# Energies as three fp32r matmuls in four PSUM banks, with the low parts of q and k made by VectorE

## What was changed

Energies become three fp32r matmuls each (high x high, low x high, high x low). ScalarE writes the high parts of q and k, VectorE subtracts them from the biased projection to make the low parts (`project_lo`). The four energy tiles of a batch have a bank each: the fourth is GB, the bank of the gate, so gate and ranks get waits. The context has two buffers; the second one and the low parts of q and k lie in places of experts 2 and 3, which are therefore loaded later, after the last energies. The first context comes in two pieces with the projection's loop turned round. The first batch's sums, positions and ranks change their place in the order, and the epsilon of the norms is added by a tensor_tensor with a constant tile.

```diff
...
         with ExitStack() as stage_w:
-            w_front = stage_w.enter_context(nc.sbuf_tensor("w_front", [P, E // 2, NC, HID], F32))
+            w_front = stage_w.enter_context(nc.sbuf_tensor("w_front", [P, 2, NC, HID], F32))
+            ctxb_sb = stage_w.enter_context(nc.sbuf_tensor("ctxb_sb", [P, CC, L], F32))
+            qkl_sb = stage_w.enter_context(nc.sbuf_tensor("qkl_sb", [P, 2, L], F32R))
             sw13_sb = stage_w.enter_context(nc.sbuf_tensor("sw13_sb", [P, NC, 2 * HID], F32))
...
             ctx_sb = early("ctx_sb", [P, CC, L])
-            qk_sb = early("qk_sb", [P, 2, L])
+            qkh_sb = early("qkh_sb", [P, 2, L], F32R)
             xth_sb, xtl_sb, pth_sb, ptl_sb = (
...
         xet_sb = xs3_sb[:, :, :, :].rearrange("p k t n -> p (k t n)")[:, 0:RING * N].rearrange("p (q c t) -> p q c t", c=NC, t=P)
+        ctx_of = [ctx_sb, ctxb_sb]
         row_of = [xnb_sb, xn_sb, xnb_sb, xn_sb]
...
         GB = bank[7]
+        EB = [S[2], S[0], S[1], GB]
...
         xs_out = sem("xs_out")
-        ctx_in = sem("ctx_in")
+        ctx_in = [sem(f"ctx_in{i}") for i in range(2)]
+        ctx0_in = [sem(f"ctx0_in{c}") for c in range(CC)]
         xt_in = sem("xt_in")
...
         const_made, ident_made = sem("const_made"), sem("ident_made")
-        proj_done, qk_ready, e_done = sem("proj_done"), sem("qk_ready"), sem("e_done")
+        proj_done, qk_ready, qklo_ready, e_done = (sem(n) for n in ("proj_done", "qk_ready", "qklo_ready", "e_done"))
         max_ready, exp_done, rinv_ready, pn_ready = (sem(n) for n in ("max_ready", "exp_done", "rinv_ready", "pn_ready"))
...
             def load_ctx(b):
-                if b >= 1:
-                    sp.wait_ge(proj_done, 2 * b)
-                sp.dma_start(ctx_sb[:, :, :], ctx_rows[b]).then_inc(ctx_in, 16)
+                if b == 0:
+                    for c in range(CC):
+                        sp.dma_start(ctx_sb[:, c, :], ctx_rows[b][:, c, :]).then_inc(ctx0_in[c], 16)
+                    return
+                if b >= 2:
+                    sp.wait_ge(proj_done, 2 * (b - 1))
+                sp.dma_start(ctx_of[b % 2][:, :, :], ctx_rows[b]).then_inc(ctx_in[b % 2], 16)
...
             sp.wait_ge(bqk_in, 32)
+            load_ctx(1)
             load_x(0)
...
             sp.dma_start(bias_sb[:, :], bias).then_inc(small_in, 16)
-            load_ctx(1)
+            load_ctx(2)
             load_x(1)
+            load_xt(1)
             load_x(2)
-            load_ctx(2)
-            load_xt(1)
+            load_ctx(3)
             load_x(3)
-            load_ctx(3)
             load_xt(2)
...
             x_lo(1, T - 1, T)
-            load_experts(1, 3)
+            load_experts(1, 2)
...
             x_lo(2, T - 1, T)
-            load_experts(3, 4)
+            pool.wait_ge(proj_done, 2 * B)
+            pool.wait_ge(e_done, G)
+            load_experts(2, 4)
...
             rstds(2, var2, var2_ready, rstd2, rstd2_ready)
-            pool.wait_ge(swlo_ready, NC)
-            load_experts(4, 6)
             scale_rows(1)
...
             rstds(3, var2, var2_ready, rstd2, rstd2_ready)
+            pool.wait_ge(swlo_ready, NC)
+            load_experts(4, 6)
             pool.wait_ge(proj_done, 2 * B)
...
                         act.wait_ge(e_done, T * b)
-                    nc.scalar.activation(qk_sb[:, i, :], S[i][:, :], ACT.Identity,
+                    nc.scalar.activation(qkh_sb[:, i, :], S[i][:, :], ACT.Identity,
                                          bias=bqk_sb[:, i:i + 1]).then_inc(qk_ready, 1)
...
                         act.wait_ge(tr_done[t % 2], used(group_p(b - 1), t))
-                    nc.scalar.activation(p_sb[:, t, :], S[(2 + t) % 3][:, :], ACT.Exp,
+                    nc.scalar.activation(p_sb[:, t, :], EB[t][:, :], ACT.Exp,
                                          bias=negmax[:, g:g + 1],
...
                 g = slice(b * T, (b + 1) * T)
-                nc.vector.tensor_scalar(var1[:, g], stat1[:, g, 1], EPS, None, ALU.add).then_inc(var1_ready, 1)
+                if b == 0:
+                    dve.wait_ge(const_made, 12)
+                nc.vector.tensor_tensor(var1[:, g], stat1[:, g, 1], eps[:, :], ALU.add).then_inc(var1_ready, 1)
+
+            def project_lo(b, lo, hi):
+                for i in range(lo, hi):
+                    dve.wait_ge(qk_ready, 2 * b + i + 1)
+                    if b == 0 and i == 0:
+                        dve.wait_ge(bqk_in, 32)
+                    if b >= 1:
+                        dve.wait_ge(e_done, T * b)
+                    nc.vector.scalar_tensor_tensor(qkl_sb[:, i, :], S[i][:, :], bqk_sb[:, i:i + 1],
+                                                   qkh_sb[:, i, :].bitcast(F32), ALU.add, ALU.subtract).then_inc(qklo_ready, 1)
...
                     dve.wait_ge(e_done, g + 1)
-                    nc.vector.reduce_max(negmax[:, g:g + 1], S[(2 + t) % 3][:, :], AX_X, negate=True).then_inc(max_ready, 1)
+                    nc.vector.reduce_max(negmax[:, g:g + 1], EB[t][:, :], AX_X, negate=True).then_inc(max_ready, 1)
...
                 g = slice(b * T, (b + 1) * T)
-                nc.vector.tensor_scalar(var2[:, g], stat2[:, g, 1], EPS, None, ALU.add).then_inc(var2_ready, 1)
-
-
+                nc.vector.tensor_tensor(var2[:, g], stat2[:, g, 1], eps[:, :], ALU.add).then_inc(var2_ready, 1)
+
+
+            project_lo(0, 0, 2)
+            maxes(0)
             ln1_stats(0, 0, 2)
-            maxes(0)
+            sums(0)
             ln1_stats(0, 2, T)
-            sums(0)
             ln1_end(0)
+            project_lo(1, 0, 1)
             for j in range(B - 1):
...
                 p_out(j, 0, 2)
+                if j == 0:
+                    project_lo(1, 1, 2)
                 if j >= 1:
                     x1(j - 1, 2, 3)
+                    project_lo(j + 1, 0, 2)
                 p_out(j, 2, T)
...
                     x1(j - 1, 3, T)
-                if j == 2:
-                    positions(0)
                 maxes(j + 1)
...
                 if j >= 1:
-                    x_out(j - 1, 0, T)
+                    x_out(j - 1, 0, 2)
+                if j == 2:
+                    positions(0)
+                if j >= 1:
+                    x_out(j - 1, 2, T)
                 x1(j, 1, 2)
...
-                pe.wait_ge(ctx_in, 16 * (b + 1))
+                pe.wait_ge(ctx_in[b % 2], 16 * ((b + 1) // 2))
                 for i in range(lo, hi):
-                    if b == 0:
-                        pe.wait_ge(wqk_in[i], 16)
                     if b >= 1:
...
                     for c in range(CC):
-                        mm = nc.tensor.matmul(S[i][:, :], wqk_sb[:, i, c, :], ctx_sb[:, c, :],
+                        mm = nc.tensor.matmul(S[i][:, :], wqk_sb[:, i, c, :], ctx_of[b % 2][:, c, :],
                                               start=(c == 0), stop=(c == CC - 1))
...
             def energies(b):
-                pe.wait_ge(qk_ready, 2 * b + 2)
+                pe.wait_ge(qklo_ready, 2 * b + 2)
                 for t in range(T):
...
                         pe.wait_ge(exp_done, T * b)
-                    if t == 3:
-                        pe.wait_ge(exp_done, g - 2)
-                    nc.tensor.matmul(S[(2 + t) % 3][:, :], qk_sb[:, 0, t * P:(t + 1) * P], qk_sb[:, 1, :],
-                                     start=True, stop=True).then_inc(e_done, 1)
+                    if t == 3 and b == B - 1:
+                        pe.wait_ge(expz_ready, 1)
+                    cols = slice(t * P, (t + 1) * P)
+                    nc.tensor.matmul(EB[t][:, :], qkh_sb[:, 0, cols], qkh_sb[:, 1, :], start=True, stop=False)
+                    nc.tensor.matmul(EB[t][:, :], qkl_sb[:, 0, cols], qkh_sb[:, 1, :], start=False, stop=False)
+                    nc.tensor.matmul(EB[t][:, :], qkh_sb[:, 0, cols], qkl_sb[:, 1, :],
+                                     start=False, stop=True).then_inc(e_done, 1)
...
                     pe.wait_ge(gate_split, 1)
+                if b + 2 < B:
+                    pe.wait_ge(exp_done, T * (b + 3))
                 for i in range(2):
...
             keep_warm(8, GB)
-            project(0, 0, 2)
+            for c in range(CC):
+                pe.wait_ge(ctx0_in[c], 16)
+                for i in range(2):
+                    if c == 0:
+                        pe.wait_ge(wqk_in[i], 16)
+                    mm = nc.tensor.matmul(S[i][:, :], wqk_sb[:, i, c, :], ctx_sb[:, c, :],
+                                          start=(c == 0), stop=(c == CC - 1))
+                    if c == CC - 1:
+                        mm.then_inc(proj_done, 1)
             pe.wait_ge(ident_made, 3)
...
                 project(j + 1, 1 if j == 0 else 0, 2)
-                if j == 2:
-                    ranks(0)
                 p_transpose(j, 2, T)
...
                     x_transpose(j - 1, 0, 2)
+                if j == 2:
+                    pe.wait_ge(exp_done, G)
+                    ranks(0)
```

(11 more changed lines are left out.)

## The computation

```python
# attention: x (4, 512, 512), ctx (4, 512, 256), Wq and Wk (128, 256)
query = jnp.einsum('bnc,dc->bnd', ctx, Wq) + bq
key = jnp.einsum('bnc,dc->bnd', ctx, Wk) + bk
energy = jnp.einsum('bnd,bmd->bnm', query, key)
attention = jax.nn.softmax(energy, axis=-1)
x = x + jnp.einsum('bln,bmn->blm', layernorm(x), attention)
# experts: on xt = layernorm(x) as 2048 rows
scores = jax.nn.sigmoid(xt @ gate.T)
_, sel = jax.lax.top_k(scores + expert_bias[None, :], 2)
# each chosen row, scaled by its score, in bf16: silu(xb @ w1e.T) * (xb @ w3e.T) @ w2e.T
# shared expert in fp32: silu(xt @ sw1.T) * (xt @ sw3.T) @ sw2.T
x = x + shared + routed
```

## The kernel as it stood

| | before |
|---|---|
| median of 3 runs | 262.01 us |
| the profiled execution | 261.46 us, span 259.7 us |
| TensorE (PE) busy | 240.0 us (92%) |
| VectorE (DVE) busy | 172.9 us (67%) |
| GpSimd (POOL) busy | 135.1 us (52%) |
| ScalarE (ACT) busy | 112.0 us (43%) |
| energies, line 1022 | 16 fp32 matmuls as 32 passes, 16.7 us busy, 6.7 us of idle time before them |
| one send of 128 rows by GpSimd, line 427 | 1009 ns, 32 of them |

### Profiler output for the unedited kernel

One profiled execution on the slowest core, in us unless ns is written; L12 is line 12 of the kernel. 1 busy time (PEld: TensorE's weight loads), 2 busy tenths in 40 slices (PEclk: granted clock), 3 DMA queues, 4 the chain that ended last, 5 costly groups with the idle time before them and its releaser, 6 DMA issues.

```text
span 259.7 us, 4047 instructions
## 1 busy us (share of the span) xinstructions
PE 240.0 (92%) x1143; PEld 152.5 (59%) x1143; DVE 172.9 (67%) x445; ACT 112.0 (43%) x215; POOL 135.1 (52%) x167
## 2 busy tenths in 40 slices
PE   7889999699968999789999999998999999998994
PEld 2324775366636778666758786654445445685772
DVE  0175795888875889996727962357676776424993
ACT  2276726464237887531577221344644454210000
POOL 3019970683425898976479750016776776730000
PEclk9999999999997999999999999999999999999999
DMA  3893791199006702692026992878998993019994
GB/s 121 323 371 116 260 186 56 45 301 234 17 0 191 178 3 87 103 216 98 0 107 134 185 334 62 105 160 165 161 204 168 186 191 102 31 53 311 363 394 174
DMA packets 52084, 42.19 MB, mean 162 GB/s; under 512 B 30302, under 2 KB 42079, under 8 KB 52064
## 3 DMA queue, kind: packets, MB, share of 16 engines
q1 hardware_dynamic: 35808, 26.70, 35.7%
q0 software_dynamic: 9808, 14.95, 26.2%
q10 hardware_dynamic: 6448, 0.29, 2.4%
HBM read 29.14 MB, written 14.88 MB: 169 GB/s over the span
## 4 chain that ended last, share of the span: by engine, by line
PE 43%; DVE 20%; POOL 13%; issue 11%; ACT 5%; DMA 5%; SPq 1%; ACTq 1%; POOLq 1%; DVEq 0%
POOL pairs_y L493 10%; PE bank L1010 6%; PE bank L1034 3%; PE bank L1022 3%; PE bank L1224 3%; POOL rows_x L427 3%; PE bank L1098 3%; PE bank L1100 3%; PE bank L1099 3%; PE bank L1166 3%; PE bank L1168 3%; PE bank L1167 3%; DVE ptl_sb L743 2%; DMA w_sb<-pairs_y 2%; DVE x_sb L828 2%
## 5 line engine op out<-in xcount | busy, mean ns | idle before, releaser
L493 POOL DMA_INDIRECT pairs_y<-ye_sb,dest_i x39 | 39.3, 1007 | 36.9 <-DVE dest_i L946 26.4
L1224 PE MATMUL bank<-w_sb,xs_sb 128*128 x156 | 40.0, 379 | 0.5 <-DMA xs_sb<-rows_x 0.5
L427 POOL DMA_INDIRECT rows_x<-xs_sb,slot_i x32 | 32.3, 1009 | 12.5 <-issue 8.1
L1098 PE MATMUL bank<-ptl_sb,xth_sb 128*128 128x512 f32 (+1 forms) x72 | 29.4, 408 | 1.4 <-DVE x_sb L828 1.4
L951 DVE TENSOR_TENSOR he_sb<-ge_sb,bank 128x256 bf16<-128x256 f32 x39 | 16.4, 420 | 18.7 <-ACT ge_sb L661 18.4
L661 ACT ACTIVATE ge_sb<-bank 128x256 f32<-128x256 f32 x39 | 14.9, 383 | 29.6 <-PE bank L1224 22.0
L1100 PE MATMUL bank<-pth_sb,xtl_sb 128*128 128x512 f32 (+1 forms) x72 | 26.7, 371 | 0.0
L1099 PE MATMUL bank<-pth_sb,xth_sb 128*128 128x512 f32 (+1 forms) x72 | 26.6, 370 | 0.0
L1240 PE MATMUL bank<-w_sb,het_sb 128*128 x78 | 23.3, 380 | 1.3 <-DVE het_sb L956 1.2
L437 POOL TENSOR_TENSOR xtl_sb<-xt_sb,xth_sb 128x512 fp32r<-128x512 f32 x16 | 21.1, 1337 | 5.3 <-ACT xth_sb L572 5.3
L1022 PE MATMUL bank<-qk_sb 128*128 128x512 f32 x32 | 16.7, 646 | 6.7 <-ACT p_sb L514 5.8
(11 more groups left out here) (193 smaller groups left out, 545.0 us busy)
## 6 DMA issues: line engine op xcount, KB each, us to landing
x_sb<-x_dram SPq DMA_DIRECT2D x4, 1024.0 KB, 7.9
xt_sb<-x_t_dram SPq DMA_DIRECT2D x4, 1024.0 KB, 5.4
w_sb<-w_t_dram POOLq DMA_DIRECT2D x8, 512.0 KB, 9.1
w_sb<-pairs_y SPq DMA_DIRECT2D x16, 256.0 KB, 6.0
out_dram<-x_sb SPq DMA_DIRECT2D x16, 256.0 KB, 5.3
ctx_sb<-ctx_t_dram SPq DMA_DIRECT2D x4, 512.0 KB, 3.6
w_sb<-w_t_dram POOLq DMA_DIRECT2D x8, 256.0 KB, 9.9
rows_x<-wqk_sb SPq DMA_DIRECT2D x8, 136.0 KB, 5.1
```

What stands on the lines that cost most here:

```text
L427: pool.indirect_dma_start(out=rows_x, out_offset=bass.IndirectOffsetOnAxis(ap=slot_i[:, k, b * T + t:b * T + t + 1], axis=0), in_=rows_sb[ ...
L493: pool.indirect_dma_start(out=pairs_y, out_offset=bass.IndirectOffsetOnAxis(ap=dest_i[:, i:i + 1], axis=0), in_=ye_sb[:, i % YRING, :], in ...
L1098: nc.tensor.matmul(O[t % 2][:, m], xth_sb[:, c, cols], ptl_sb[:, c, m], start=(c == 0), stop=False)
L1224: mm = nc.tensor.matmul(HE[r][:, :], xet_sb[:, i % RING, c, :], w13_sb[:, bass.ds(experts[i], 1), c, :], start=(c == 0), stop=(c == NC - 1))
```

## Measured

Run time went down by 0.7%.

| | before | after |
|---|---|---|
| median | 262.35 us, 9 runs (261.64 to 266.1) | 260.26 us, 9 runs (259.06 to 261.12) |
| ratio of after to before | | 0.993, 95% interval 0.9903 to 0.9958 |
| the profiled execution | 261.46 us, span 259.7 us | 260.64 us, span 258.9 us |

The kernel is 2.1 us faster by the medians. The forecast was 259.7 us, a gain of 2.3. One run of before, at 266.1 us, was a slow one, and the ratio leaves it out. The two profiled executions are only 0.8 us apart.

A forecast was written before the change was run, and what follows sets the result against it. It took TensorE to bound the attention stage, VectorE close behind. Faster energies and the fourth bank, less waits for low parts, gave nearly 5 us of lead; GpSimd's late normalising left about 2.3: 259.7 us, range 257.2 to 262.0.

The forecast's parts named there:

- The pause for the exponential goes: Attention, fourth energy of a batch: fourth bank removes the wait, 3.15 us in the last batch, and the doubled duration behind.
- Three fp32r matmuls take less than one fp32: Energies: 0.69 against about 0.87 us, about 2.7 us over 16; TensorE waits about 0.7 us for low parts.
- Nearly 5 us of lead before GpSimd's step: Attention, TensorE's lead before GpSimd normalises the last batch: 0.3 us in batch 1, about 1 next, 3.5 in the last.
- GpSimd normalises the last batch from 88.3 on: Last batch: after four sends, normalising starts near 88.3, lasts 2.70 us; transposes of P can't end before about 91.5.
- TensorE keeps 2.3 us behind it: After the last transposes of P: about 2.3 us of lead remain, and what follows is the same chain shifted.
- The way to a slower kernel: Later expert loads crowd GpSimd's queue, late rows delay the expert loop beyond the lead: 263.5 us; chance of slower 0.11.

The follow-up runs named there:

- the old start put back: Changed kernel with the first context again in one transfer and the first projection again q first, then k: 260.14 us, ratio 0.9924.
- the new start alone: Kernel before with only the first context in two transfers and the first projection's loop over context halves outside, q and k inside: 261.78 us, ratio 0.9963.

## Afterwards

### Why the prediction was right

The main cause of the outcome, 260.26 us against 262.35, ratio 0.993 (0.9903 to 0.9958): with four banks for the energies TensorE no longer waits for an exponential and runs up to 8.2 us ahead within the attention stage. 1.7 us of that go in a wait for VectorE at the second norm. GpSimd, which sends four groups of rows before it normalises the last batch, takes 4.5 more, and 2.0 us are left at the next gate. With the normalising put ahead of the sends, and nothing else changed, the kernel took 255.87 us (0.9763). The same turn in the kernel before gave 0.9958 (0.9919 to 0.9997), because there TensorE came to the transposes of P only at 92 us, with P normalised by 86.1. A part of this is of the change's own making: it moved the positions of the first batch, so that the sends could start only at 81.83 us, 3.64 us after GpSimd was free. No run put the positions back alone.

- **The pause for the exponential goes, and the clock with it stays up.** Right at that place. 5.8 us of waits before the fourth energy became none, and attention of the third batch began at 72.80 us instead of 79.70. Later, behind another wait, the clock did fall (below).
- **Three fp32r matmuls take less than one fp32 (0.69 against about 0.87 us), while TensorE waits for the low parts.** Right as two sizes: the fp32 energy is 0.86 us from start to start, so 0.17 less each and 2.7 us over 16. But they cancel. In the last batch the wait was 0.82 us and the twelve matmuls took 3.06 us with their tail (69.90 to 72.96), together 3.88; as eight plain fp32 passes they started without a wait and took 3.70. Over the four batches the waits ahead of the energies' first matmul were 3.9 us, against 0.9 with plain fp32. With GpSimd's order out of the way, fp32r and plain fp32 energies came out alike (0.9763, 0.9732 to 0.9794, and 0.9759, 0.9698 to 0.982). So what pays is the fourth bank, with what came beside it (the second context buffer, the moved orders), and not the split; a run with the fourth bank and nothing else wasn't made. The forecast counted 2.7 us for the faster matmuls as a gain and the wait beside it; on balance the runs show nothing of it.
- **Nearly 5 us of lead before GpSimd's step: 0.3, about 1 and 3.5 us in three batches.** Too small. It was 8.2 us at the first transposes of the last interleaved norm and 6.5 at the second ones. Two terms were mis-sized. In the first batch 0.3 us was forecast and 2.3 measured, then 1.3 more up to the last projection. Of the 2.3 us, 1.2 are no effect of the change: the first projection took 4.90 us in one profile and 6.04 in the other. In the profile of the kernel before with only GpSimd's two steps turned it took 3.67, and attention of the first batch began at 25.56, so only 1.1 us later than in the changed kernel. By the last projection that no longer counts: it began at 68.48 there and at 68.24 in the kernel before, against 64.61. In the last batch the energies gave 3.3 us, as forecast, but another 1.25 came behind them: the first attention matmuls, which had run at the slow level of the clock after the old wait of 3.15 us, no longer did. With the old start put back in the changed kernel the time stayed at 260.14 us (0.9924).
- **GpSimd normalises the last batch from 88.3 on, and the transposes of P end near 91.5.** Measured 86.88 and 91.13 (87.82 + 3.31). This step, which cuts any lead to what GpSimd's order allows, was the right one. The larger lead moved it 1.4 us up. But from the start of the normalising to the end of the transposes the forecast allowed 3.2 us, and it took 4.25, and the slow matmuls behind took 0.7 us more. So the forecast of 2.3 us and the result of 2.1 agree because this step decided both; that the two errors within it cancelled is luck.
- **TensorE keeps 2.3 us behind it.** It kept 2.7 at the end of the transposes and 2.0 at the next gate; behind the gate 1.4 us were left at the expert loop and 0.8 at the end of the two profiles, while the medians are 2.1 us apart. What the forecast left out is that such a pause can also lower the clock: the granted clock was 0.88 from 90 to 100 us, the mean of a slow part and a fast one, and the first matmuls started 0.42 us apart. With GpSimd's two steps turned the wait of 2.21 us went, and from the start of the transposes to the gate it took 4.48 us instead of 6.54. Together that is how 4.4 us came of it where 1.5 to 3 were expected.
- **The way to a slower kernel: the experts, loaded later, crowd GpSimd's queue, and the rows of the last batches land late.** It didn't happen: the expert loop began at 158.81 us instead of 160.22.

The Trainium skill, TensorE: Matmul & The Clock Gate, section "What's actually happening", says that how many matmuls run at the slow level of the clock at a kernel's start is "run-variable". The profiles agree, by the pace of the passes: of two kernels that start with the same instructions, one took 6.04 us for the eight passes and the other 3.67, and of two with the new start, 4.90 and 3.73.

What stays open: with GpSimd's old order the form with four banks and plain fp32 energies (262.26 us, 0.9977) looked about 0.5% slower than the changed kernel (0.993). Its profile was level up to the expert loop and lost the rest behind it, to a wait of 1.55 us for gathered rows and a low clock (0.72 from 238 to 242 us); the two intervals overlap by 0.001, and it wasn't settled whether this is chance.

### What to carry to other kernels

Before summing what a change removes, walk on along the interleaved stages to the first step that another in-order engine gates, and look at what stands ahead of that step in its queue: here it was four sends whose rows are first read in the expert loop, at 158.81 us. A lead that arrives at such a step is cut to whatever the step allows, and a turn of two lines there (normalise first, then send) was worth twice the whole change, but only together with it. Where a bank is the bottleneck, try the bank without the new arithmetic first: here plain fp32 energies in four banks gave the same 0.976 once GpSimd's order was turned.

### What the runs showed of the hardware

- A wait of TensorE can cost more than its length, and not in each execution. In the changed kernel the wait of 2.21 us was followed by transposes of 3.31 us instead of 1.91 (a part of that is the last tile of P, ready only at 89.8 us) and by matmuls 0.42 us apart (1.2 GHz) instead of 0.23 (2.4 GHz). With the old start put back, the same wait of 2.21 us was followed by transposes of 2.67 us and matmuls 0.23 us apart. A shorter wait did it too: with plain fp32 energies in four banks, matmuls 0.43 us apart and a granted clock of 0.73 (80 to 85 us) followed a wait of 1.74 us, while in the changed kernel the clock stayed at 1.00 after 1.75.
- GpSimd and VectorE slow each other. With VectorE's subtraction of two SBUF tensors beside it, GpSimd's four tensor_scalar on 128x512 took 4.62 us instead of 2.7 to 2.9, and the subtraction 3.42 us instead of 2.50; from the first start to the last end it was 5.24 us (84.46 to 89.70), about the sum of 2.50 and 2.70. In the kernel before the same subtraction beside two of GpSimd's took 3.59 us and those 3.44, against 2.53 in the changed kernel with VectorE idle. The Trainium skill, GPSIMD Engine Reference, section "Key points", names contention with VectorE instructions that have two SBUF inputs; these rows agree.
- An early start can be spent at once. In the kernel before with the new start alone, the energies began 3.3 us earlier, most of it by a first projection at full pace, and attention 1.1: the fourth energy waited 1.59 us for its bank, the next context came 0.39 us late, and four fp32 passes took 3.64 us instead of 1.88, with a granted clock of 0.67 from 15 to 20 us.
